# A fused attention and feed-forward block: another order of the steady steps on all five engines, with the second transpose of the normalised rows behind two groups of the fourth layer

## The chip, the cores and the metric

The kernel runs on one core of one Trainium2 chip. The time is device microseconds of that core for one execution of the whole program. The kernel before takes 1775.59 us (median of 3 runs, 1774.92 to 1776.16).

## The reference

For 64 rows of 128 tokens and 256 features, one decoder block with gates is computed:

```
x = x + tanh(g_xattn) * (softmax(causal(q k^T / sqrt(16))) v  -> concat -> Wo, + bo)     q from layernorm(x), k and v from ctx, 16 heads of 16
x = x + tanh(g_ffn) * ffn(layernorm(x))
ffn(x): h = silu(x w1^T s1) * (x w2^T s2);  h = gelu(h h1^T s);  h = gelu(h h2^T s);  out = h w3^T s3
```

The hidden width is 1024, the hidden weights are ternary (-1, 0, 1) with one scale for each output feature.

## The kernel before

Two rows (256 tokens) make a block; there are 32 blocks. The attention of a block runs beside the feed-forward part of the block before it. All weights stay in SBUF. The layers' products are taken in the type fp32r. Each activation is split into a high part (rounded to that type) and a low part (the rest), and both parts are multiplied with the same weights; that is why almost every tile passes ScalarE (ACT, which rounds or applies the function), then VectorE (DVE) or GpSimd (POOL), which subtracts.

The order of the work is written out by hand as one list of steps, `ORDER` (line 42). Each engine walks the same list (its `body`, inside a hardware loop over the blocks) and emits only the steps that are its own; a step with `+` belongs to the next block's attention. So the list sets the order on each engine, and semaphores alone set the order between engines. `PROLOGUE` (line 34) comes ahead of the first steady pass, `LAST` (line 54) is the feed-forward part of the last block. There are 31 steady passes.

The steps that the change and the prediction speak of:

- PE: `L1.k` to `L3.k` are the groups of eight matmuls of the first three layers (lines 1056 to 1094), `L4.k` a quarter of the fourth layer, eight matmuls into one bank for both rows (lines 1110 to 1125). `Q`, `K`, `V` and `O` are projections (`project`, line 968), `S.t` scores of four heads (line 998), `PV.t` probabilities times values (line 1010). `To.k` transposes the attention's heads of one row, `X2.k` the normalised rows `x2n` (line 1145), each two transposes.
- ACT: `e.t` exponentials (line 867), `a1` tanh, `a2` and `a3` gelu (line 884), `h` rounding to `ha`; `to`, `x2`, `q`, `k` and `v` copy or round what PE left (`x2` at line 944 writes `x2T_hi`).
- DVE: `s.t` mask (line 651), `m.t` maximum, `g` and `f` the silu product (lines 680 and 687), `b2` and `b3` sums of the two halves (line 698), `w3.p` the low parts of the last hidden layer (line 704), `nh` sums of the heads (line 668), `o.k` the residual with the statistics of the second norm (lines 785 to 793), `n2.k` the normalised row (line 799), `x2` the low part `x2T_lo` (line 804), `y` the scaled output (line 770).
- POOL: `i.t` shift of the maximum, `p.t` the two parts of the probabilities, `l` and `w2` low parts (lines 548 and 553), `nm` division of the heads (line 526), `n2` and `st` the inverse roots, `rx`, `z`, `v`.
- SP issues the DMAs, in list order: `lx`, `lt`, `lc` and `lr` load x, x transposed (`xT`), the context and the residual; `qw`, `kw`, `qr` and `kr` write the parts of queries and keys to DRAM and read them back in another layout (four loads for each row); `D.t` transposes probabilities by DMA (line 400); `mv` copies x1 for the block before (line 409), `sy` stores the output.

`L1.0` waits until both rows of `x2T_lo` are there (line 1061), `X2.k` waits for `x2n` (line 1143), `n2.k` on DVE for POOL's inverse root, that for `o.k`, and that for PE's `O.k`. `L4.k` waits for `w3.k` (line 1116). `Q` waits for the load of `xT` (line 980). `lr` waits for `x1` of both rows (line 361), and the other loads of the next block stand behind it on SP.

```
for kind, k, ahead in table(n):
    blk = n + ahead
...
    if kind == "L1" and ffn_on:
        use = ffn_bank(j, k)
        before_ffn(pe, j, k)
        if k == 0:
            wait(pe, x2lo_ready, ROWS * j + ROWS)
```

Of the kernel before, what the change touches and what calls it, by code (L numbers as in the profile page):

```python
# [28 lines left out]
def steps(text):  # L29
    return [(step.rstrip("+").split(".")[0], int((step.rstrip("+") + ".0").split(".")[1]), int(step[-1] == "+"))  # L30
            for step in text.split()]
# [8 lines left out]
    X2.0 X2.1 v+ m.0+ to.1 i.0+ o.1 x2.0 kr.1+ n2.1 rx+ S.1+ lr+ x2.1 s.1+ e.0+ qr.1+ m.1+  # L40
""")
ORDER = steps("""
    L1.0 i.1 S.2 L1.1 L1.2 s.2 Q.0+ g.0 p.0 L1.3 l.0 lt+ L1.4 a1.0 a1.1 lc+ S.3 S.4 f.0 e.1 p.1 a1.2 l.1 L1.5 lx+
    D.0 h.0 l.2 g.1 L1.6 S.5 l.3 h.1 l.4 D.1 l.5 l.6 l.7 a1.3 f.1 g.2 a1.4 i.2 L1.7 i.3 f.2 h.2 i.4 g.3 f.3 g.4 p.2
    K+ w2.0 h.3 s.3 PV.0 PV.1 f.4 i.5 g.5 f.5 a1.5 L2.0 kw+ L2.1 g.6 L2.2 f.6 g.7 h.4 L2.3 f.7 L2.4 L2.5 a1.6 q.0+
    S.6 S.7 m.2 L2.6 L2.7 p.3 Q.1+ m.3 h.5 w2.1 D.2 D.3 a1.7 PV.2 PV.3 s.4 h.6 m.4 L3.0 L3.1 b2.0 k+ h.7 e.2 nh.0
    s.5 w2.2 e.3 L3.2 e.4 a2.0 To.0 a2.1 a2.2 e.5 b2.1 a2.3 a2.4 p.4 m.5 b2.2 b2.3 L3.3 w2.3 b2.4 s.6 s.7 PV.4 b2.5
    w2.4 w2.5 b2.6 w2.6 b2.7 w2.7 a2.5 a2.6 PV.5 O.0 m.6 m.7 i.6 L3.4 L3.5 nh.1 p.5 kr.0+ D.4 b3.0 nm.0 nm.1 a2.7
    q.1+ st+ b3.1 b3.2 e.6 L3.6 nh.2 PV.6 to.0 PV.7 o.0 V+ b3.3 w3.0 i.7 To.1 w3.1 e.7 D.5 mv b3.4 L3.7 a3.0 a3.1
    b3.5 a3.2 nh.3 qw+ O.1 L4.0 S.0+ D.6 b3.6 L4.1 p.6 a3.3 p.7 S.1+ nm.2 n2.0 nm.3 w3.2 a3.4 a3.5 v+ D.7 b3.7 a3.6  # L50
    kr.1+ X2.0 to.1 sy o.1 s.0+ n2.1 w3.3 a3.7 m.0+ x2.0 qr.0+ qr.1+ i.0+ X2.1 x2.1 rx+ e.0+ L4.2 y.0 z.0 z.1
    L4.3 s.1+ m.1+ lr+
""")
LAST = steps("""
    L1.0 mv a1.0 L1.1 g.0 f.0 a1.1 L1.2 h.0 a1.2 g.1 f.1 l.0 L1.3 h.1 a1.3 g.2 f.2 l.1 sy L1.4 h.2 a1.4 g.3 f.3 l.2
# [1172 lines left out]
```

## Time and profile before

| | |
|---|---|
| median of 3 runs | 1775.59 us |
| the profiled execution | 1775.41 us |
| its span, first to last instruction | 1773.3 us |
| granted TensorE clock, mean | 0.985 |
| PE, PEld | 1715.1 us (97%), 1471.3 us (83%) |
| DVE, ACT, POOL | 1317.5 us (74%), 1313.8 us (74%), 1092.5 us (62%) |
| chain that ended last | PE 89%, DVE 3%, issue 2%, ACT 1%, POOL 1% |

PE is the row of the matmuls, PEld that of the weight loads, which overlap the matmuls. The matmuls are pipelined and their ends are modelled, so starts say more than ends. The chain is followed back from the last instruction to what released each one.

### The profile page before, as it was taken

The numbers are of one execution on the slowest core, as the hardware profiler recorded it, in microseconds if no ns is written. First come the engines' busy times: TensorE is split into PE (matmuls) and PEld (weight loads), VectorE is DVE, ScalarE is ACT, GpSimd is POOL, SyncE is SP. The second block draws the span as 40 slices with busy tenths as digits, with TensorE's granted clock in tenths as the row PEclk, the third lists the DMA queues.
The fourth block names the chain that finished last, engine by engine and source line by source line (L and its number), as shares of the span: only waits on it lengthen the run. The fifth ranks groups of instructions, "written<-read, shape, count | busy, mean of one in ns | idle before, by whom it ended". The sixth has DMA issues, their size and how long they took to land.

```text
span 1773.3 us, 39570 instructions
## 1 busy us (share of the span) xinstructions
PE 1715.1 (97%) x11078; PEld 1471.3 (83%) x11078; DVE 1317.5 (74%) x2774; ACT 1313.8 (74%) x3022; POOL 1092.5 (62%) x1645
## 2 busy tenths in 40 slices
PE   4599999999999999999999999999999999999999
PEld 3488888888888888888888888888888888888878
DVE  4777877777777777777777777777777777777765
ACT  3677777777777778777778777778777778777774
POOL 3567556567656567656567656667656667656652
PEclk8599999999999999999999999999999999999999
DMA  8544444544444544444444444444444544444420
GB/s 299 186 123 119 124 136 136 142 119 118 121 133 136 142 124 115 123 130 136 142 128 115 118 130 136 142 130 114 116 133 133 145 131 115 115 133 130 131 55 19
DMA packets 362539, 229.29 MB, mean 129 GB/s; under 512 B 274704, under 2 KB 332304, under 8 KB 360976
## 3 DMA queue, kind: packets, MB, share of 16 engines
q1 hardware_dynamic: 360352, 217.14, 44.3%
q10 hardware_dynamic: 2160, 11.81, 1.7%
q8 instruction: 14, 0.23, 0.1%
q14 instruction: 13, 0.11, 0.0%
HBM read 113.53 MB, written 41.94 MB: 88 GB/s over the span
## 4 chain that ended last, share of the span: by engine, by line
PE 89%; DVE 3%; issue 2%; ACT 1%; POOL 1%; DVEq 0%; POOLq 0%; ACTq 0%
PE ffn L1031 68%; PE work L971 12%; PE pv L1022 3%; PE s_bank L1006 2%; PE work L1145 2%; DVE x L785 1%; DVE x2n L799 1%; DVE stats L788 1%; PE s_bank L1031 1%; PE work L1031 1%; ACT probs L871 0%; DVE moments L791 0%; PE pv L1031 0%; DVEq L262 0%; POOL hb L553 0%
## 5 line engine op out<-in xcount | busy, mean ns | idle before, releaser
L1031 PE MATMUL ffn<-hb,W 128*128 128x512 f32 x2008 | 495.3, 399 | 0.4 <-POOL hb L553 0.3
L1031 PE MATMUL ffn<-ha,W 128*128 128x512 f32 x2008 | 470.1, 391 | 0.3 <-POOL ha L548 0.3
L698 DVE TENSOR_REDUCE full<-ffn 128x256 f32<-128x512 f32 x502 | 342.5, 687 | 168.7 <-PE ffn L1031 164.3
L1031 PEld LDWEIGHTS ffn<-ha,W 128*128 128x128 f32 x2008 | 370.8, 188 | 77.5 <-POOL ha L548 0.7
L1031 PEld LDWEIGHTS ffn<-hb,W 128*128 128x128 f32 x2008 | 367.7, 188 | 79.6 <-POOL hb L553 7.3
L871 ACT ACTIVATE probs<-probs,exp_bias 128x128 f32<-128x128 f32 x1024 | 320.8, 390 | 41.8 <-POOL exp_bias L516 40.7
L508 POOL TENSOR_TENSOR p_parts<-probs,p_parts 128x512 f16<-128x512 f32 x256 | 298.5, 1166 | 20.5
L553 POOL TENSOR_TENSOR hb<-full,hb 128x256 fp32r<-128x256 f32 x256 | 187.4, 737 | 111.8 <-ACT full L889 103.8
L889 ACT ACTIVATE full<-full,cols 128x256 f32<-128x256 f32 x512 | 253.1, 494 | 0.0
L1031 PE MATMUL ffn<-x2T_hi,W 128*128 128x256 f32 x1004 | 251.8, 287 | 1.2 <-DVE full L691 0.6
L1031 PE MATMUL ffn<-x2T_lo,W 128*128 128x256 f32 x1004 | 248.2, 283 | 0.0
L658 DVE SCALAR_TENSOR_TENSOR probs<-s_bank,rstd,causal 128x512 f32<-128x512 f32 x256 | 188.3, 746 | 45.2 <-PE s_bank L1006 41.9
L548 POOL TENSOR_TENSOR ha<-full,ha 128x256 fp32r<-128x256 f32 x256 | 184.0, 737 | 39.9 <-ACT ha L903 36.2
L1031 PEld LDWEIGHTS ffn<-x2T_hi,W 128*128 128x128 f32 x1004 | 193.0, 192 | 7.6 <-DVE full L691 6.7
L1031 PEld LDWEIGHTS ffn<-x2T_lo,W 128*128 128x128 f32 x1004 | 193.2, 192 | 0.0
L888 ACT ACTIVATE ha<-full,cols 128x256 fp32r<-128x256 f32 x256 | 128.5, 502 | 86.0 <-DVE full L698 85.7
L506 POOL CAST p_parts<-probs 128x512 f16<-128x512 f32 x256 | 158.2, 618 | 45.6 <-ACT probs L871 45.3
L666 DVE TENSOR_REDUCE negmax<-probs 128x4 f32<-128x512 f32 x256 | 168.7, 680 | 2.2
L912 ACT ACTIVATE full<-ffn,half_s 128x256 f32<-128x256 f32 x251 | 117.8, 470 | 65.0 <-PE ffn L1031 37.2
L1031 PE MATMUL ffn<-W,ha 128*128 128x256 f32 x992 | 142.0, 291 | 0.0
L526 POOL TENSOR_TENSOR heads<-head_sum,rden 128x128 f32<-128x128 f32 x128 | 52.4, 421 | 142.4 <-DVE head_sum L677 142.4
L888 ACT ACTIVATE hb<-full,cols 128x256 fp32r<-128x256 f32 x256 | 127.6, 498 | 8.1 <-DVE full L698 7.3
(126 smaller groups left out, 2502.5 us busy)
## 6 DMA issues: line engine op xcount, KB each, us to landing
k<-k_saved SPq DMA_DIRECT2D x256, 128.0 KB, 2.7
q<-q_saved SPq DMA_DIRECT2D x256, 128.0 KB, 2.8
k_saved<-k_parts SPq DMA_DIRECT2D x32, 512.0 KB, 2.9
q_saved<-q_parts SPq DMA_DIRECT2D x32, 512.0 KB, 2.9
wnat<-in_ffn_w ACTq DMA_DIRECT2D x11, 1024.0 KB, 6.2
xT<-in_x_T SPq DMA_DIRECT2D x32, 256.0 KB, 3.2
cT<-in_ctx_T SPq DMA_DIRECT2D x32, 256.0 KB, 3.4
x_in<-in_x SPq DMA_DIRECT2D x32, 256.0 KB, 3.6
```

The costliest lines, as they stand in the source:

```text
L506: pool.tensor_copy(p_parts[:, t % 2, 0], probs[:, t % PSLOTS]).then_inc(p_hi_ready, 1)
L508: pool.tensor_tensor(p_parts[:, t % 2, 1], probs[:, t % PSLOTS], p_parts[:, t % 2, 0], ALU.subtract)\
L548: pool.tensor_tensor(ha_lo[:, k], full[:, k % 4], ha_hi[:, k], ALU.subtract)\
L553: pool.tensor_tensor(hb_lo[:, k], full[:, k % 4], hb_hi[:, k], ALU.subtract)\
L658: dve.scalar_tensor_tensor(probs[:, slot], s_bank[t % SBANKS][:].rearrange("p (h t) -> p h t", h=4), rstd[:, t // QROW:t // QROW + 1], cau ...
L666: dve.tensor_reduce(negmax[:, slot], probs[:, slot], AX_X, ALU.max, negate=True).then_inc(max_ready, 1)
L698: dve.tensor_reduce(full[:, m % 4], src[:].rearrange("p (a t) -> p t a", a=2), AX_X, ALU.add).then_inc(done, 1)
L871: last = act.activation(probs[:, slot, h], probs[:, slot, h], ACT.Exp, bias=exp_bias[:, slot, h:h + 1])
L888: act.activation(hi[:, m], f, ACT.Gelu, scale=scales[:, m:m + 1]).then_inc(hi_sem, 1)
L889: act.activation(f, f, ACT.Gelu, scale=scales[:, m:m + 1]).then_inc(hi_sem, 1)
L971: last = pe.matmul(dst, lhsT(kt), rhs(kt), start=kt == 0, stop=kt == KE - 1)
L1031: return pe.matmul(dst, w, h, **flags)
```

## The change

Only the list `ORDER` is replaced. It holds the same 223 steps in another order; `PROLOGUE`, `LAST` and all functions stay.

```
 ORDER = steps("""
-    L1.0 i.1 S.2 L1.1 L1.2 s.2 Q.0+ g.0 p.0 L1.3 l.0 lt+ L1.4 a1.0 a1.1 lc+ S.3 S.4 f.0 e.1 p.1 a1.2 l.1 L1.5 lx+
-    D.0 h.0 l.2 g.1 L1.6 S.5 l.3 h.1 l.4 D.1 l.5 l.6 l.7 a1.3 f.1 g.2 a1.4 i.2 L1.7 i.3 f.2 h.2 i.4 g.3 f.3 g.4 p.2
-    K+ w2.0 h.3 s.3 PV.0 PV.1 f.4 i.5 g.5 f.5 a1.5 L2.0 kw+ L2.1 g.6 L2.2 f.6 g.7 h.4 L2.3 f.7 L2.4 L2.5 a1.6 q.0+
-    S.6 S.7 m.2 L2.6 L2.7 p.3 Q.1+ m.3 h.5 w2.1 D.2 D.3 a1.7 PV.2 PV.3 s.4 h.6 m.4 L3.0 L3.1 b2.0 k+ h.7 e.2 nh.0
-    s.5 w2.2 e.3 L3.2 e.4 a2.0 To.0 a2.1 a2.2 e.5 b2.1 a2.3 a2.4 p.4 m.5 b2.2 b2.3 L3.3 w2.3 b2.4 s.6 s.7 PV.4 b2.5
-    w2.4 w2.5 b2.6 w2.6 b2.7 w2.7 a2.5 a2.6 PV.5 O.0 m.6 m.7 i.6 L3.4 L3.5 nh.1 p.5 kr.0+ D.4 b3.0 nm.0 nm.1 a2.7
-    q.1+ st+ b3.1 b3.2 e.6 L3.6 nh.2 PV.6 to.0 PV.7 o.0 V+ b3.3 w3.0 i.7 To.1 w3.1 e.7 D.5 mv b3.4 L3.7 a3.0 a3.1
-    b3.5 a3.2 nh.3 qw+ O.1 L4.0 S.0+ D.6 b3.6 L4.1 p.6 a3.3 p.7 S.1+ nm.2 n2.0 nm.3 w3.2 a3.4 a3.5 v+ D.7 b3.7 a3.6
-    kr.1+ X2.0 to.1 sy o.1 s.0+ n2.1 w3.3 a3.7 m.0+ x2.0 qr.0+ qr.1+ i.0+ X2.1 x2.1 rx+ e.0+ L4.2 y.0 z.0 z.1
-    L4.3 s.1+ m.1+ lr+
+    i.1 s.2 p.0 a1.0 L1.0 S.2 lx+ g.0 L1.1 Q.0+ L1.2 L1.3 l.0 L1.4 S.3 lc+ lt+ p.1 f.0 a1.1 S.4 l.1 g.1 e.1 D.0 l.2
+    l.3 L1.5 h.0 a1.2 a1.3 D.1 l.4 h.1 l.5 l.6 i.2 a1.4 f.1 l.7 i.3 L1.6 g.2 kw+ f.2 g.3 L1.7 f.3 K+ PV.0 g.4 h.2
+    s.3 f.4 PV.1 h.3 a1.5 L2.0 i.4 g.5 f.5 g.6 f.6 S.5 L2.1 L2.2 p.2 D.2 L2.3 h.4 g.7 S.6 p.3 L2.4 a1.6 w2.0 f.7 m.2
+    i.5 S.7 L2.5 s.4 m.3 D.3 h.5 L2.6 q.0+ a1.7 h.6 L2.7 m.4 b2.0 w2.1 k+ p.4 w2.2 Q.1+ h.7 e.2 PV.2 PV.3 e.3 L3.0
+    e.4 nm.0 a2.0 L3.1 a2.1 L3.2 a2.2 s.5 m.5 w2.3 e.5 b2.1 nh.0 b2.2 To.0 s.6 w2.4 b2.3 PV.4 a2.3 b2.4 m.6 s.7 w2.5
+    L3.3 w2.6 a2.4 PV.5 b2.5 b2.6 w2.7 m.7 b2.7 a2.5 O.0 D.4 i.6 nh.1 kr.0+ a2.6 p.5 L3.4 L3.5 b3.0 nm.1 a2.7 q.1+
+    st+ b3.1 b3.2 L3.6 e.6 PV.6 e.7 PV.7 V+ to.0 nh.2 b3.3 w3.0 To.1 o.0 b3.4 a3.0 i.7 w3.1 p.6 b3.5 L3.7 p.7 D.5
+    a3.1 b3.6 a3.2 qw+ nh.3 sy a3.3 O.1 mv w3.2 D.6 a3.4 a3.5 n2.0 a3.6 D.7 nm.2 S.0+ nm.3 kr.1+ L4.0 qr.0+ S.1+ v+
+    b3.7 X2.0 qr.1+ o.1 w3.3 to.1 s.0+ n2.1 m.0+ L4.1 L4.2 a3.7 x2.0 lr+ x2.1 i.0+ y s.1+ rx+ X2.1 z.0 m.1+ L4.3 z.1
+    e.0+
 """)
```

Read out for single engines, the parts that move most are these (before, then after):

```
PE    ... L1.2 Q.0+ L1.3 ...                 ... Q.0+ L1.2 L1.3 ...
PE    ... L1.6 S.5 L1.7 ... L2.5 S.6 S.7 L2.6    ... L2.0 S.5 L2.1 L2.2 L2.3 S.6 L2.4 S.7 L2.5
PE    ... To.0 L3.3 PV.4 PV.5 O.0            ... To.0 PV.4 L3.3 PV.5 O.0
PE    O.1 L4.0 S.0+ L4.1 S.1+ X2.0 X2.1 L4.2 L4.3      O.1 S.0+ L4.0 S.1+ X2.0 L4.1 L4.2 X2.1 L4.3
DVE   nh.3 b3.6 n2.0 w3.2 v b3.7 o.1 s.0+ n2.1 w3.3 m.0+ x2.0 x2.1 y.0      b3.6 nh.3 w3.2 n2.0 v b3.7 o.1 w3.3 s.0+ n2.1 m.0+ x2.0 x2.1 y.0
ACT   e.6 to.0 e.7 a3.0                      e.6 e.7 to.0 a3.0
POOL  nm.2 n2.0 nm.3                         n2.0 nm.2 nm.3
SP    lt lc lx D.0 ... kr.0 D.4 D.5 mv qw D.6 D.7 kr.1 sy qr.0 qr.1 lr       lx lc lt D.0 ... D.4 kr.0 D.5 qw sy mv D.6 D.7 kr.1 qr.0 qr.1 lr
```

## Rows read from the trace of the kernel before

In a timeline the columns are: start in us from the span's start, length in us, engine, line, operation, output and inputs, shapes, the number of instructions merged into the row, and in brackets the idle time before it and what ended it.

**Rows 1.** The windows view of one steady pass: instructions in brackets, clock, DMA share, GB/s.

```profile
934.94:987.96 53.02, 52.81 (x347) 45.45 (x346) 40.20 (x86) 40.41 (x95) 33.83 (x52) 1.00 0.46 128
```

**Rows 2.** The waits of PE: us in total, times, longest.

```profile
PE work L1145 <- DVE x2n L799: 8.6, 31, 2.2
```

**Rows 3.** The timeline of PE, from To.1 to the next pass's L1.0.

```profile
979.83 0.38 PE L1145 MATMUL work<-ident,heads 128*128 128x128 f32 x2
979.97 2.09 PE L1031 MATMUL ffn<-hb,W 128*128 128x512 f32 x8
981.90 1.08 PE L971 MATMUL work<-aw,oT 128*128 128x256 f32 x4
982.63 1.30 PE L1031 MATMUL ffn<-W,ha 128*128 128x256 f32 x8
983.77 0.40 PE L1006 MATMUL s_bank<-k,q 128*128 128x256 f32 x2
...
985.21 0.38 PE L1145 MATMUL work<-ident,x2n 128*128 128x128 f32 x2
985.80 0.41 PE L1145 MATMUL work<-ident,x2n 128*128 128x128 f32 x2 [0.20 <-DVE x2n L799]
985.96 2.16 PE L1031 MATMUL ffn<-W,ha 128*128 128x256 f32 x16
987.96 0.28 PE L1031 MATMUL ffn<-x2T_hi,W 128*128 128x256 f32 x1
```

**Rows 4.** The timeline of DVE in the same stretch, o.1 to x2.

```profile
983.10 0.48 DVE L785 SCALAR_TENSOR_TENSOR x<-work,gates,xres 128x256 f32<-128x256 f32 x1 [0.25 <-PE work L971]
...
984.31 0.15 DVE L793 TENSOR_SCALAR var_eps<-moments 128x1 f32<-128x1 f32 x1
984.58 0.75 DVE L658 SCALAR_TENSOR_TENSOR probs<-s_bank,rstd,causal 128x512 f32<-128x512 f32 x1
985.24 0.40 DVE L799 TENSOR_SCALAR x2n<-x,moments,rstd 128x256 f32<-128x256 f32 x1
985.56 0.69 DVE L704 TENSOR_TENSOR ha<-full,ha 128x512 fp32r<-128x512 f32 x1
986.17 0.68 DVE L666 TENSOR_REDUCE negmax<-probs 128x4 f32<-128x512 f32 x1
986.76 0.74 DVE L804 TENSOR_TENSOR x2T_lo<-work,x2T_hi 128x256 fp32r<-128x256 f32 x2
```

**Rows 5.** The timeline of ACT, the rounding behind X2.1.

```profile
986.24 0.38 ACT L944 ACTIVATE x2T_hi<-work 128x256 fp32r<-128x256 f32 x1 [0.23 <-PE work L1145]
```

**Rows 6.** The timeline of all engines where L1.3 begins.

```profile
938.36 0.48 DVE L691 SCALAR_TENSOR_TENSOR full<-ffn,half_s,full 128x256 f32<-128x256 f32 x1
...
938.90 0.19 PEld L1031 LDWEIGHTS ffn<-x2T_hi,W 128*128 128x128 f32 x1 [0.21 <-DVE full L691]
...
939.00 0.19 PEld L1031 LDWEIGHTS ffn<-x2T_lo,W 128*128 128x128 f32 x1
939.12 0.28 PE L1031 MATMUL ffn<-x2T_lo,W 128*128 128x256 f32 x1
```

**Rows 7.** The timeline of POOL, nm.3.

```profile
978.93 0.40 POOL L526 TENSOR_TENSOR heads<-head_sum,rden 128x128 f32<-128x128 f32 x1 [4.45 <-DVE head_sum L677]
```

**Rows 8.** The timeline of SP: D.4 and D.5, kr.1, sy, lr, the third load.

```profile
963.07 4.90 SPq L405 DMA_TRANSPOSE pT<-p_parts  x2
...
974.40 2.51 SPq L396 DMA_DIRECT2D k<-k_saved  x4
977.29 0.40 SPq L417 DMA_DIRECT2D out<-y  x1
...
983.74 0.40 SPq L362 DMA_DIRECT2D xres<-in_x  x1
...
986.01 0.38 SPq L352 DMA_DIRECT2D x_in<-in_x  x1
```

**Rows 9.** The DMA issues: engine, count, KB each, median us to landing.

```profile
x_in<-in_x SPq DMA_DIRECT2D x32, 256.0 KB, 3.6
```

## The prediction

> **What bounds the kernel now.** I read the windows of one steady block first, then the waits, then the timelines of the stretch where PE waits. One pass of the steady table takes 53.02 us, and PE is busy for 52.81 of them at full granted clock [rows 1]; the other engines have 12 us or more to spare. So PE sets the pace, 31 passes long, and an order can only take away time in which PE stands still, or add some. The waits view has one PE wait that comes every pass: the second transpose of `x2n`, X2.1, 31 times, 8.6 us in all [rows 2]. That view counts from modelled ends; I go by starts. X2.0 starts at 985.21 and X2.1 at 985.80, 0.59 later, where the two transposes of To.1 take 0.14 (979.83 to 979.97) [rows 3]. X2.1 thus stands still for 0.45 a pass, 13.9 us in 31, and that bounds what can be had: 0.8%. The reason is in the DVE timeline: x2n.1 (line 799, 985.24) stands behind the mask s.0 (984.58) and ends at 985.64, and X2.1 starts 0.15 later [rows 3, 4].
>
> **What the change does not do.** The multiset of steps is the same on every engine, so no instruction is added or removed. ScalarE's sequence of exp/tanh against gelu steps changes table six times a pass in both orders; that part of the description is priced at nothing. It moves things, and what counts is PE's tail from O.1 to the next L1.0, 981.90 to 987.96, 6.06 us [rows 3].
>
> **The tail, old and new.** Old order: O.1 L4.0 S.0 L4.1 S.1 X2.0 X2.1 L4.2 L4.3. By starts: O.1 0.73; L4.0 1.14; S.0, L4.1 and S.1 1.44 together, which is 12 matmuls of 0.12, so a group of eight is 0.96 and an S 0.24; X2.0 0.59; X2.1 0.16; L4.2 and L4.3 2.00 [rows 3]. New: O.1 S.0 L4.0 S.1 X2.0 L4.1 L4.2 X2.1 L4.3. I leave the 0.18 that the first group behind O.1 costs where it is, and charge 1.04 for the first group behind a transpose (2.00 less 0.96): 0.73 + 0.24 + 1.14 + 0.24 + 0.14 + 2.00 + 0.14 + 1.04 = 5.67. Without any wait the tail is 0.39 shorter, and X2.1 comes 4.49 after O.1's start instead of 3.90.
>
> Is x2n.1 there by then? o.1 starts 1.20 behind O.1 and its last part ends at 984.46, +2.56 [rows 4]. DVE now runs w3.3 ahead of s.0 and x2n.1. Its input, the last gelu, hangs on b3.7, which DVE does ahead of o.1, so it doesn't wait. Start to start, w3.3 takes 0.61 and s.0 0.66; x2n.1 then starts at about +3.77, ends at +4.17, and X2.1 may start at +4.32: 0.17 ahead of need. w3.3 ends near +3.2, and L4.3 needs it at +4.6. The old wait goes.
>
> **What is late next: L1.0.** It waits for both halves of x2T_lo. In the old order two groups, 2.00, lay between X2.1 and L1.0; now one does. Behind X2.1 come the rounding on ACT, 0.44 later and 0.38 long [rows 5], and the subtraction on DVE: the two take 0.74 together, so 0.41 alone with the overlap [rows 4], 0.04 for the hand-over. DVE has finished m.0 and x2.0 by then (about +5.1) and is free. So x2T_lo is complete 1.27 behind X2.1's start. The nearest row of a wait of this sort is L1.3: f.0 (line 691) starts at 938.36, takes 0.48, and the weight load that waited for it starts at 938.90, 0.06 later [rows 6]. L1.0's weight load can thus start at +1.33. Unhindered its matmul would start at 0.14 + 1.04 = +1.18, and its load 0.12 ahead of that, as the loads of 939.00 and the matmul of 939.12 stand to each other [rows 6]: +1.06. The wait is 0.27 if the load has to wait, 0.15 if only the matmul does. I take 0.24, near the upper end, because the row of L1.3 shows the load itself idle for 0.21 until f.0 was done.
>
> The Trainium skill ("TensorE: Matmul & The Clock Gate", section on the array of 16 sub-arrays) says that PE's queue is a partial reorder window that can pull weight loads ahead of matmuls in flight. By that rule L1.0's wait would be the smaller one; the row of L1.3 speaks against it for a load that carries the wait itself.
>
> **Other moves.** S.5 to S.7 go in between L2 groups one by one, PV.4 goes ahead of L3.3, Q.0 ahead of L1.2. Each adds or removes a switch of the kind of matmul; the two switches in rows 3 cost 0.08 (behind a transpose) and 0.18 (behind O.1). I bound these together by -0.05 and +0.18 and take +0.07, nearer to the cheap switch. nh.3 goes behind b3.6 on DVE, 0.6 to 0.7 later by the reduction's length; nm.3 behind it now ends at 979.33 [rows 7], but b3.6 also starts earlier now, right behind L3.6, so nm.3 ends some 0.3 later: To.1 at 979.83 keeps about 0.1 to 0.2. Cover gone would cost 0.1. nm.2 stands behind n2.0 on POOL, but nm.3 is still the last to come. On ACT, to.0 stands behind e.7, which no longer waits for To.0; O.0 comes three steps later. On ACT and DVE the rest moves within idle time.
>
> **The DMA queue.** kr.0 goes behind D.4: D.4 begins at 963.07, D.4 and D.5 issue within 4.90, and four issues like kr.0's take 2.51 [rows 8], so behind D.4's own issue (a good 1.2) D.5 stands at about 967, where it stood for p.5's split anyway; its cover until PV.5 is To.0, PV.4 and the whole of L3.3, and without that cover PV.5 would wait some tenths. The store sy and mv go between qw and D.6; D.6 waits for p.6's split in any case, and L3.4 to L3.6 lie between it and PV.6. sy no longer stands between kr.1 and qr.0, which saves its issue (977.29, 0.40 long) [rows 8], so that qr.0 comes earlier, as S.0 does by 1.1. mv must land ahead of o.0, which now stands behind b3.3 and w3.0, so later. The loads for the next block turn round: lx, lc, lt instead of lt, lc, lx. Their start hangs on o.1's x1 (983.58; the load of xres is issued at 983.74) [rows 4, 8]. So xT, which Q.0 needs, becomes the third: issued at 986.01 and, with the median 3.6 of the load that was third, landed at 989.61, 1.65 behind L1.0 [rows 8, 9]. Q.0 comes two groups of L1 and one S behind L1.0 in the new order, 2.16 (it was 3.12). L1.0 itself is now 5.91 behind O.1 instead of 6.06, so the margin is 0.51 - 0.15 = 0.36. I price it at nothing, with 0 and +0.3 a pass as ends.
>
> **The sum.** -0.39 + 0.24 + 0.07 = -0.08 a pass, 31 times: -2.5 us. The profiled execution took 1775.41 us (its span 1773.3 and 2.1 around it), 0.2 under the median of the runs, so I forecast 1772.9 us. Prologue and last block keep their tables.
>
> **Rivals.** (1) L1.0 hardly waits. For it: x2.1 on ACT and DVE stand free, and if only the matmul waits while its weight load runs ahead, the wait is 0.15. By that the sum is -0.17 a pass, 1770.1; with no wait and +0.05 of switches it is -0.34, -10.5 us, 1764.9. The first of the two, with 0.08 as the row of L1.3 speaks against it, is also what the Trainium skill's rule named above would make of it; the second has 0.10. Against it: the chain of 1.27 is made of measured lengths and is longer than 1.06 however it is cut. Chance 0.18 together.
> (2) Slower: Q.0 waits for xT. The mechanism is the one of the DMA queue: one more load's issue and landing in front of PE. It decides when the third load takes more than about 3.95 us from issue to landing, where its median is 3.6; at 4.3 Q.0 would wait 0.34 a pass, +10.5, 1783; at 4.1 it is +0.15 a pass, +4.7 on top of -2.5, 1777.6. For it: it is the third of three loads in a burst, and nothing holds PE's next work back from it. Against it: xT has long rows, and qr.0 and qr.1 are out of the way earlier. Chance 0.17.
> (3) The change does nothing: as the wait only moves from X2.1 to L1.0, a few hundredths more for To.1, L1.7 or the switches bring the sum to zero: 1775. Chance 0.10.
>
> **How the numbers follow.** The forecast, that the wait moves from X2.1 to L1.0 and shrinks, has 0.55; its own range, by its bounds (-0.39 + 0.15 - 0.05 to -0.39 + 0.27 + 0.18, so -0.29 to +0.06 a pass), is 1766.4 to 1777.3. Faster or slower is counted from 0.2%, 3.5 us, about what a measurement of this kernel can tell from no change. Of the forecast's 0.55, 0.18 lies beyond -3.5 us and 0.02 beyond +3.5. With rival 1 faster has 0.36; slower is 0.15 of rival 2, 0.02 of the forecast and 0.03 of rival 3, 0.20; 0.44 is left for the same. The range 1765 to 1780 leaves out the outermost of rival 1 and the worse half of rival 2.
>
> **What would show it.** In the changed profile the wait of X2.1 on x2n is gone from the waits, and a wait of PE or of its weight loads on x2T_lo (line 804) stands there some 31 times with 0.1 to 0.3 us; a pass takes 52.9. If that wait is missing and a pass takes 52.7 or less, rival 1 is right. If PE's line 971 waits for xT by DMA in most passes, rival 2 is. A wait of To.1 on heads (line 526) would show that the margin there was read too wide.

## The result, and the profile after

The changed kernel takes 1781.44 us (median of 8 runs, 1778.76 to 1783.61) against 1775.26 us of the kernel before beside it (8 runs, 1773.34 to 1776.70): 1.0034 times the time before, 95% interval 1.0025 to 1.0043, 6.2 us slower. The forecast was 1772.9 in a range of 1765 to 1780, so it lies outside and on the wrong side. The profiled execution took 1779.53 us, its span is 1777.5 us, 4.2 more than before.

The windows view of one steady pass (PE, PEld, DVE, ACT, POOL busy, clock, DMA share, GB/s) answers to [rows 1]:

```profile
938.22:991.27 53.05, 52.95 (x346) 45.72 (x345) 40.51 (x86) 40.46 (x95) 35.24 (x52) 1.00 0.46 127
```

A steady pass takes 53.05 where it took 53.02. The forecast was 52.9. By the starts of L1.0, the mean of passes 3 to 30 is 53.05 after and 53.02 before. POOL is busy for 1.41 us more in a pass of the same instructions. The waits answer to [rows 2] (us in total, times, longest):

```profile
PEld ffn L1031 <- DVE x2T_lo L804: 6.3, 30, 0.8
PE work L1145 <- DVE x2n L799: 2.2, 1, 2.2
PE work L1145 <- POOL heads L526: 4.2, 4, 1.9
PE work L971 <- DMA xT<-in_x_T: 5.1, 2, 3.2
```

The wait for `x2n` is gone from the steady passes (31 times before, once now) and a wait of L1.0's weight load on `x2T_lo` has come, as forecast. Two rows have grown that were not forecast to: To.1's waits for `heads` (2.6 us and twice in the kernel before), and Q.0's for `xT` (2.8 us and once before). Of the two more waits for `heads` one stands in the first steady pass (0.2 us) and one in the second (0.8 us); what To.1 loses in the later passes is shorter than this view lists and is read from starts below. The timeline of PE from To.1 to the next L1.0 answers to [rows 3]:

```profile
983.46 0.41 PE L1145 MATMUL work<-ident,heads 128*128 128x128 f32 x2
983.62 2.08 PE L1031 MATMUL ffn<-hb,W 128*128 128x512 f32 x8
985.54 1.02 PE L971 MATMUL work<-aw,oT 128*128 128x256 f32 x4
986.21 0.59 PE L1006 MATMUL s_bank<-k,q 128*128 128x256 f32 x2
986.63 1.11 PE L1031 MATMUL ffn<-W,ha 128*128 128x256 f32 x8
987.58 0.40 PE L1006 MATMUL s_bank<-k,q 128*128 128x256 f32 x2
987.82 0.38 PE L1145 MATMUL work<-ident,x2n 128*128 128x128 f32 x2
987.96 2.16 PE L1031 MATMUL ffn<-W,ha 128*128 128x256 f32 x16
989.96 0.38 PE L1145 MATMUL work<-ident,x2n 128*128 128x128 f32 x2
990.09 1.19 PE L1031 MATMUL ffn<-W,ha 128*128 128x256 f32 x8
991.27 0.39 PE L1031 MATMUL ffn<-x2T_hi,W 128*128 128x256 f32 x1
991.49 0.28 PE L1031 MATMUL ffn<-x2T_lo,W 128*128 128x256 f32 x1
```

From O.1 to L1.0 it is 985.54 to 991.27, 5.73 us: 0.33 less than before, and 0.18 less than the 5.67 + 0.24 of the sum. X2.0 is followed after 0.14, X2.1 after 0.13. The chain behind X2.1 in the timelines of DVE, ACT and the weight loads (the first rows answer to [rows 4], the ACT row to [rows 5], the last to [rows 6]):

```profile
987.99 0.69 DVE L704 TENSOR_TENSOR ha<-full,ha 128x512 fp32r<-128x512 f32 x1
988.60 0.75 DVE L658 SCALAR_TENSOR_TENSOR probs<-s_bank,rstd,causal 128x512 f32<-128x512 f32 x1
989.26 0.41 DVE L799 TENSOR_SCALAR x2n<-x,moments,rstd 128x256 f32<-128x256 f32 x1
990.37 0.38 ACT L944 ACTIVATE x2T_hi<-work 128x256 fp32r<-128x256 f32 x1 [1.75 <-PE work L1145]
990.79 0.42 DVE L804 TENSOR_TENSOR x2T_lo<-work,x2T_hi 128x256 fp32r<-128x256 f32 x1 [0.20 <-ACT x2T_hi L944]
991.27 0.19 PEld L1031 LDWEIGHTS ffn<-x2T_hi,W 128*128 128x128 f32 x1 [0.19 <-DVE x2T_lo L804]
```

x2n.1 ends at 989.67, 4.13 behind O.1 (forecast 4.17), so X2.1 at 989.96 is not held up. `x2T_lo` is whole at 991.21, 1.25 behind X2.1 (forecast 1.27), and L1.0's weight load and first matmul start at 991.27, 1.31 behind X2.1. So far the prediction holds. What it lacks stands just ahead of this stretch, around nm.3 (all engines, answers to [rows 7]):

```profile
982.37 0.68 DVE L704 TENSOR_TENSOR ha<-full,ha 128x512 fp32r<-128x512 f32 x1
982.53 0.78 POOL L526 TENSOR_TENSOR heads<-head_sum,rden 128x128 f32<-128x128 f32 x1 [2.67 <-DVE head_sum L677]
...
983.42 0.20 PEld L1145 LDWEIGHTS work<-ident,heads 128*128 128x128 f32 x2 [0.47 <-issue]
```

nm.3 takes 0.78 us where it took 0.40, while DVE runs w3.2 (line 704) beside it. It ends at 983.31 and To.1 starts 0.15 later, at 983.46: 45.24 behind the pass's L1.0, where it was 44.89. The view calls the idle time of the weight load "issue"; it ends when the heads are there. The mean lengths of steps in passes 3 to 30 (start to start) say what that is worth: V and To.1 together grew from 1.95 to 2.24, **+0.29 a pass**, about what the new tail gave.

The other loss stands in the first steady pass, which takes 58.62 us after and 54.12 before, in one profiled execution of each. Windows of 3 us from its L1.0 on, after:

```profile
83.01:86.01 3.00, 3.00 (x14) 3.00 (x15) 1.75 (x3) 1.12 (x4) 1.80 (x4) 0.50 0.39 118
86.01:89.01 3.00, 1.21 (x6) 0.91 (x5) 2.00 (x5) 1.76 (x6) 0.39 (x1) 0.50 1.03 304
89.01:92.01 3.00, 2.92 (x10) 2.59 (x11) 0.00 (x0) 0.18 (x1) 2.44 (x3) 0.50 0.11 24
92.01:95.01 3.00, 3.00 (x25) 3.00 (x25) 1.72 (x4) 1.65 (x5) 0.50 (x1) 0.95 0.39 87
```

The same of the kernel before:

```profile
85.66:88.66 3.00, 3.00 (x14) 3.00 (x15) 1.75 (x3) 1.12 (x4) 2.09 (x4) 0.50 0.65 171
88.66:91.66 3.00, 3.00 (x24) 2.89 (x24) 2.21 (x6) 2.24 (x8) 0.40 (x1) 1.00 0.89 259
91.66:94.66 3.00, 3.00 (x28) 3.00 (x27) 2.60 (x7) 1.93 (x6) 2.78 (x4) 1.00 0.09 20
```

Both begin with the granted clock at 0.50, the lower of its two levels (1.2 GHz). Before, PE stays busy and the clock is at 1.00 from the second window. After, PE is busy for 1.21 of the second 3 us, and the clock stays at 0.50 for two windows more. In these 9 us there are 30 matmuls instead of 66. What it waits for stands in the timeline: the issue of the load on SP (answers to [rows 8]), and Q.0's first matmul on PE, with its idle time in brackets:

```profile
85.29 0.35 SPq L357 DMA_DIRECT2D xT<-in_x_T  x1
...
89.09 2.05 PE L971 MATMUL work<-xT,aw 128*128 128x256 f32 x4 [1.88 <-DMA xT<-in_x_T]
```

In the first pass the loads come much later against L1.0 than in a steady one: xT is issued 2.28 us behind L1.0 here. In the steady pass above it is issued at 989.65, ahead of L1.0. The DMA issues show that this third load, now xT, lands after a median of 3.5 us (it answers to [rows 9]), and no steady pass waits for it:

```profile
xT<-in_x_T SPq DMA_DIRECT2D x32, 256.0 KB, 3.5
```

The 4.2 us by which the spans differ are put together thus: prologue up to the first L1.0 -2.65, first pass +4.50, second +0.97, passes 3 to 30 +0.9, the end +0.46. The first of these is no effect of the change: `PROLOGUE` is the same in every kernel here, and over the profiled executions of all runs the first L1.0 starts anywhere from 82.71 to 86.11.

### The profile page after: what moved, and what is told of

It reads as the page before. It is cut to its first block, busy times and chain, and to the rows that moved or that the text cites. A ratio compares the mean times of both kernels' runs of the same rounds, so it can differ in the third digit from the quotient of the medians.

```text
span 1777.5 us, 39541 instructions
## 1 busy us (share of the span) xinstructions
PE 1718.8 (97%) x11078; PEld 1479.7 (83%) x11078; DVE 1326.2 (75%) x2774; ACT 1316.6 (74%) x3022; POOL 1134.9 (64%) x1645
## 4 chain that ended last, share of the span: by engine, by line
PE 92%; DMA 2%; SPq 2%; DVE 1%; issue 1%; ACT 1%; POOL 1%; DVEq 0%; ACTq 0%; POOLq 0%
PE ffn L1031 70%; PE work L971 12%; PE s_bank L1006 3%; PE pv L1022 3%; PE work L1145 2%; PE s_bank L1031 1%; SPq L392 1%; DMA xT<-in_x_T 1%; DMA x_prev<-x 1%; PE work L1031 1%; SPq L396 0%; DMA q_saved<-q_parts 0%; DMA aw<-in_attn_w 0%; SPq L405 0%; ACT probs L871 0%
## 5 line engine op out<-in xcount | busy, mean ns | idle before, releaser
L1031 PE MATMUL ffn<-ha,W 128*128 128x512 f32 x2008 | 481.4, 392 | 0.6 <-POOL ha L548 0.6
L1031 PE MATMUL ffn<-x2T_hi,W 128*128 128x256 f32 x1004 | 257.0, 294 | 0.9 <-DVE x2T_lo L804 0.5
L666 DVE TENSOR_REDUCE negmax<-probs 128x4 f32<-128x512 f32 x256 | 173.7, 679 | 2.2
L1031 PE MATMUL ffn<-W,ha 128*128 128x256 f32 x992 | 137.8, 287 | 0.0
L567 POOL TENSOR_TENSOR rstd<-var_eps,minus_half 128x1 f32<-128x1 f32 x64 | 47.7, 745 | 135.2 <-DVE var_eps L793 135.2
```

The lines of the kernel that those rows point to most:

```text
L666: dve.tensor_reduce(negmax[:, slot], probs[:, slot], AX_X, ALU.max, negate=True).then_inc(max_ready, 1)
L1031: return pe.matmul(dst, w, h, **flags)
```

## The experiments

The theory after the result: the steady passes lose at To.1 because w3.2 slows nm.3, and the first pass loses because Q.0 meets xT late at the low clock. The rivals: the loss is spread over the steady passes, or To.1's wait comes from the later place of nh.3 alone, or from PE's own order.

Each kernel was timed in five rounds against the kernel before, 1774.71 (first four), 1774.60 (next four) and 1773.98 us (last four). "Pass" is the mean of passes 3 to 30 and "first" the first pass, both by the starts of L1.0 in one profiled execution. The ratio rests on all runs and differs by up to 0.0009 from the quotient of the two medians.

| | median us | ratio [95% interval] | pass | first |
|---|---|---|---|---|
| before | 1775.26 | 1 | 53.02 | 54.12 |
| changed | 1781.44 | 1.0034 [1.0025, 1.0043] | 53.05 | 58.62 |
| e1_first_pass | 1776.56 | 1.0012 [1.0003, 1.0021] | 53.04 | 54.23 |
| e2_loads | 1777.56 | 1.0015 [1.0006, 1.0024] | 53.04 | 55.75 |
| e3_w32_later | 1772.62 | 0.9985 [0.9976, 0.9994] | 52.80 | 58.09 |
| e4_nh3_first | 1771.15 | 0.9983 [0.9974, 0.9992] | 52.79 | 56.35 |
| e5_tail | 1777.53 | 1.0017 [1.0007, 1.0026] | 52.94 | 57.91 |
| e6_all | 1763.46 | 0.9946 [0.9932, 0.9959] | 52.65 | 55.33 |
| e7_q0_on_before | 1777.75 | 1.0023 [1.0013, 1.0032] | 53.02 | 58.10 |
| e8_tail_on_before | 1767.71 | 0.9964 [0.9951, 0.9978] | 52.77 | 54.19 |
| e9_q0_only | 1774.90 | 1.0008 [0.9999, 1.0016] | 53.01 | 54.55 |
| e10_loads_only | 1775.30 | 1.0006 [0.9998, 1.0015] | 53.01 | 55.05 |
| e11_dve_on_before | 1784.06 | 1.0054 [1.0040, 1.0067] | 53.26 | 55.77 |
| e12_w32_beside_nm3 | 1775.19 | 1.0008 [0.9998, 1.0018] | 53.02 | 55.38 |

**Parts of the change undone.** e1 walks the old list in the first pass alone:

```
+FIRST = steps(""" ...the list of before... """)
-            return ORDER
+            return FIRST if isinstance(n, int) and n == 1 else ORDER
```

> The first steady pass alone keeps the order of before; passes 2 to 31 have the new one. Theory A (the loss is made in the first pass, where Q.0 comes earlier and xT is loaded third, 58.6 us against 54.1): the first pass falls to about 54 to 55 us, the others stay at 53.05, and the time is some 4 to 5 us under the changed kernel, 0.5 to 2 us over the one before. Rival B (the steady passes or the place of the code lose it): the time stays within 1.5 us of the changed kernel.

The first pass is back at 54.23, and 3.9 us of the 6.2 go (0.22% of 1775): most of the loss lies there. e2 turns only the loads back:

```
-SP lx+ lc+ lt+
+SP lt+ lc+ lx+
```

> The new order, with the three loads in the old sequence: xT first, then the context, then x. Theory A1 (the load that became third is what Q.0 waits for in the first pass): xT is issued 1.0 us earlier in that pass, the wait of PE's line 971 on xT falls from 2.8 us to about 1.7, the first pass to 57.5 us or less, total 1 to 2 us under the changed kernel. Rival A2 (it is Q.0's earlier place in PE's order alone): no change of more than 0.5 us. In the steady passes neither expects a difference.

It takes more than was expected off the first pass (2.9 of the 4.5 us). In its trace Q.0 doesn't wait for xT at all; the 1.6 us that are left lie within the spread of first passes without such a wait (54.12 to 55.77, see the last section), so they can't be called a price of Q.0's place. e3 and e4 turn to the steady passes; each moves one step of DVE:

```
 e3  -DVE w3.2 n2.0            e4  -DVE b3.6 nh.3
     +DVE n2.0 w3.2                +DVE nh.3 b3.6
```

> The new order, with the low part w3.2 behind the normalised row n2.0 on VectorE, so that it no longer runs beside nm.3 on GpSimd. Theory C (GpSimd's nm.3 takes 0.78 instead of 0.40 us because VectorE's subtraction of two SBUF tiles runs at the same time): nm.3 takes 0.40, To.1 waits 0.0 to 0.05 instead of 0.27 a pass, a pass takes 52.8, the time is 7 to 9 us under the changed kernel. Rival D (nm.3 is late because nh.3 stands behind the sum b3.6): nm.3 starts at the same time and To.1's wait stays at 0.2 or more.

> The new order, with the head sums nh.3 ahead of the sum b3.6 on VectorE again, as before the change; w3.2 stays directly behind b3.6. Theory C and rival D both expect To.1's wait to go (nm.3 runs 0.6 earlier and beside b3.6, which reads PSUM): a pass of 52.8, 7 to 9 us under the changed kernel, nm.3 at 0.40 by theory C. If the time gained there is given back (a later wait, O.1 or L1.0), it stays within 2 us of the changed kernel.

Either move takes 0.25 off a pass and To.1's wait is gone (V back at 1.81 from 2.07), by two different means. In e4 nm.3 still stands behind nh.3, starts 0.25 earlier than in the changed kernel, and its length is back at 0.40 because the reduction b3.6 now runs beside it; in e3 it starts as late as in the changed kernel but without w3.2 next to it. DVE and POOL in e3:

```profile
980.69 0.41 DVE L799 TENSOR_SCALAR x2n<-x,moments,rstd 128x256 f32<-128x256 f32 x1
980.86 0.50 POOL L526 TENSOR_TENSOR heads<-head_sum,rden 128x128 f32<-128x128 f32 x1 [2.66 <-DVE head_sum L677]
981.01 0.89 DVE L704 TENSOR_TENSOR ha<-full,ha 128x512 fp32r<-128x512 f32 x1
```

nm.3 ends after 0.50. Now w3.2, which starts second, takes 0.89 instead of 0.68. So each of the two can slow the other, and the one that comes second carries most of it; what makes up nm.3's own 0.10 over 0.40 (x2n's instruction runs beside its start) is not told apart. nm.3 starts as late here as in the changed kernel, 44.31 behind L1.0, and To.1 doesn't wait: rival D, the later place of nh.3 by itself, is out. That e3 and e4 beat the kernel before also shows that the new tail is a gain by itself.

**The tail.** e5 starts from the changed kernel, e8 from the kernel before:

```
 e5  -PE  S.0+ L4.0 S.1+ X2.0 L4.1 L4.2 X2.1 L4.3      e8  -PE  O.1 L4.0 S.0+ L4.1 S.1+ X2.0 X2.1 L4.2 L4.3
     +PE  S.0+ L4.0 X2.0 L4.1 L4.2 X2.1 S.1+ L4.3          +PE  O.1 L4.0 S.0+ S.1+ X2.0 L4.1 L4.2 X2.1 L4.3
     -DVE w3.3 s.0+ n2.1                                   -DVE s.0+ n2.1 w3.3
     +DVE s.0+ n2.1 w3.3                                   +DVE w3.3 s.0+ n2.1
```

> The changed kernel with two moves at the end of the pass: PE takes the fourth-layer groups and switches of S.1 behind X2.1 instead of ahead of it, and DVE runs the subtraction of w3.3 behind n2.1 instead of ahead. Theory: L1.0's weight load waits for the second half of x2T_lo since the last subtractions and the evictions stand close ahead of it; with more of PE's work between X2.1 and L1.0 that wait (0.31 us a pass) falls to about 0.03, X2.1 keeps standing without a wait, and a steady pass falls from 53.05 to about 52.8 us: about 7 us under the changed kernel, near 1774. Rival: x2n's second half comes late for the earlier X2.1, or w3.3 late for L4.3, the wait only moves, and the pass stays at 53.0 or above: 1780 to 1782.

> The kernel before with the tail of the change alone: the second transpose follows two fourth-layer groups on PE, and w3.3 stands ahead of s.0 on DVE. By the tail term of the sum (X2.1's wait of 0.45 goes, L1.0's load waits some 0.24 to 0.31 instead): a steady pass of 52.9 us, 0.1 less than before, about 3 us off, near 1772. Rival, that L1.0's wait eats all of it: 53.0 and no change. A second rival, that w3.3 ahead of s.0 makes the mean and the eviction late: over 53.1, 3 us or more over the kernel before.

e8 gains more than was expected: 0.245 a pass, 6.9 us. Its steps give the account: X2.0 and X2.1 take 0.48 less, L4.3 and L1.0 0.32 more, L4.1 and L4.2 together the same, Q.0 and L1.3 0.07 less. Its waits are those that were forecast, and the third row tells of the 0.07:

```profile
PEld ffn L1031 <- DVE x2T_lo L804: 6.4, 30, 0.9
PE work L1145 <- DVE x2n L799: 2.4, 1, 2.4
PEld ffn L1031 <- DVE full L691: 0.5, 1, 0.5
```

In the kernel before, the third is the wait of L1.3's weight load on f.0 that [rows 6] show, in almost every pass:

```profile
PEld ffn L1031 <- DVE full L691: 6.7, 29, 0.9
```

In e8 f.0 ends 3.75 behind L1.0 instead of 3.90 (mean of passes 3 to 30), and L1.3's load no longer waits for it.

e5 misses: a pass falls by 0.11, not 0.25 to 0.28. Of the 0.31 that I had counted as L1.0's wait, 0.08 is the price of the first group behind a transpose, which S.1 now pays (0.24 to 0.32), and 0.10 stays between L1.0's first two matmuls (L1.0 takes 1.06 as in the changed kernel).

**The first pass, on the kernel before.** e7 takes both moves, e9 and e10 one each:

```
 e7 and e9   -PE L1.1 L1.2 Q.0+ L1.3      e7 and e10  -SP lt+ lc+ lx+
             +PE L1.1 Q.0+ L1.2 L1.3                  +SP lx+ lc+ lt+
```

> The kernel before with one part of the change alone: Q.0 stands ahead of L1.2, and the loads go x, c, then xT. If the first pass is lost because Q.0 is reached before xT has landed while the granted clock is still low: first pass 57 to 58.6 us instead of 54.1, steady passes as before at 53.0, 3 to 4.5 us over the kernel before, near 1778.5. Rival, that the first pass was lost elsewhere (the tail or the tables): no change, within 1 us of the kernel before.

> The kernel before with Q.0 ahead of L1.2 and the loads left in their old order (xT first). Theory: in the first pass the loads are issued about 1.0 us behind L1.0 instead of ahead of it, xT lands near 3.6 behind L1.0, and Q.0, one group earlier and at the half clock, meets it late by 0.3 to 0.6: first pass 55 to 56 us, 1 to 2 us over the kernel before; steady passes 53.0. Rival, that the place of Q.0 alone makes the loss whatever the order of the loads: first pass 57 or more, 3 us or more over the kernel before.

> The kernel before with the loads in the order x, c, xT, and Q.0 left behind L1.2. Theory: xT is issued 2.3 us behind the first L1.0 and lands near 5.9, where Q.0 is due at 4.4: it waits 1 to 2 us and the clock comes up later too: first pass 56 to 57.5 us, 2 to 3 us over the kernel before; steady passes 53.0. Rival, that the order of the loads costs nothing unless Q.0 is also moved up: first pass 54.1 to 54.5 and no change.

e7 makes the long first pass without anything else of the change, +3.98 us by the trace and +3.2 by the medians, and its steady passes are those of before. Alone, the two moves cost 0.4 (e9) and 0.9 us (e10) in the first pass of their traces. The windows of the first 9 us tell why. e7:

```profile
84.37:87.37 3.00, 3.00 (x14) 3.00 (x15) 1.89 (x3) 1.13 (x4) 2.24 (x4) 0.53 0.59 166
87.37:90.37 3.00, 0.92 (x6) 0.74 (x5) 1.86 (x5) 1.64 (x5) 0.40 (x1) 0.90 1.00 276
90.37:93.37 3.00, 3.00 (x14) 2.90 (x15) 0.00 (x0) 0.19 (x1) 0.00 (x0) 0.67 0.11 24
```

e10:

```profile
84.97:88.00 3.03, 3.03 (x14) 3.03 (x15) 1.78 (x3) 1.12 (x4) 2.05 (x4) 0.51 0.58 175
88.00:91.00 3.00, 2.27 (x17) 2.05 (x17) 2.23 (x6) 2.28 (x8) 0.36 (x1) 1.00 0.95 265
91.00:94.00 3.00, 3.00 (x26) 2.95 (x25) 1.64 (x5) 1.39 (x5) 2.82 (x4) 1.00 0.01 1
```

In e10 PE stands for 0.73 us and the clock is at 1.00 when it goes on. In e7 it stands for 2.08 us, and the clock, which had risen (0.90), falls to 0.67 in the next window: behind a wait of 2 us lies work at the lower clock that makes the loss 4 in this execution. That second half is not fixed. In e4, which has both moves too, Q.0 waits 1.58 us, the clock is up when PE goes on, and the first pass takes 56.35:

```profile
88.71:91.71 3.00, 3.00 (x24) 2.90 (x24) 0.59 (x2) 0.83 (x3) 2.44 (x3) 1.00 0.05 10
```

The wait itself is much the same in all five traces with both moves: 1.88 (changed), 1.65 (e3), 1.58 (e4), 1.84 (e5) and 2.08 us (e7), against 0.27 in e9, 0.73 in e10 and none in the kernel before. So the two moves together make a wait that is longer than the sum of what each makes alone, and what the clock adds to it differs from execution to execution. By the medians the two single moves come to 0.9 and 1.3 us, both within their uncertainty; the intervals of the times don't tell whether they are worth less together than e7. e9 and e10 both fell short of what was expected of them.

**nm.3, on the kernel before.** e11 makes the moves of DVE and POOL around To.1, e12 puts w3.2 beside nm.3 without delaying it:

```
 e11  -DVE  nh.3 b3.6 n2.0 w3.2       e12  -DVE nh.3 b3.6 n2.0 w3.2
      +DVE  b3.6 nh.3 w3.2 n2.0            +DVE nh.3 w3.2 b3.6 n2.0
      -POOL nm.2 n2.0 nm.3
      +POOL n2.0 nm.2 nm.3
```

> The kernel before with the moves on DVE and POOL around To.1 alone: nh.3 behind b3.6, w3.2 ahead of n2.0, and POOL's nm.2 behind n2.0. Theory: nm.3 starts 0.3 us later and takes 0.78 instead of 0.40 beside w3.2; it ends 0.7 later, past the margin of To.1 (0.35 to 0.5), and each pass is 0.25 to 0.3 longer: 53.3 us, 8 us over the kernel before, near 1783. Rival, that the wait of To.1 in the changed kernel comes from what PE did ahead of it: nm.3 stays within the margin, 53.0 to 53.05, and no change.

> The kernel before with one move on DVE: w3.2 directly behind nh.3, so that it runs beside nm.3, which starts no later than before. Theory of the shared port: nm.3 takes 0.7 to 0.8 us instead of 0.40, ends near To.1's start, and a pass grows by 0.1 at most (53.0 to 53.1, within 3 us of the kernel before): the stretch alone stays nearly inside the margin, the stretch and the later start together go past it. Rival, that nm.3 was long in the changed kernel for another reason, such as its place behind n2.0 and nm.2: it takes 0.40 to 0.45 here.

e11 takes 53.26 a pass and is 10.1 us slower than the kernel before by the medians (9.6 by the ratio), 2 more than was expected; in the profiled execution 1.65 of that is its first pass. PE's order is that of before here, so the rival that PE's own order makes To.1's wait is out. In e12 nm.3 is long as well, with its old place in POOL's order:

```profile
980.64 0.68 DVE L704 TENSOR_TENSOR ha<-full,ha 128x512 fp32r<-128x512 f32 x1
980.80 0.78 POOL L526 TENSOR_TENSOR heads<-head_sum,rden 128x128 f32<-128x128 f32 x1 [4.45 <-DVE head_sum L677]
...
981.73 0.41 PE L1145 MATMUL work<-ident,heads 128*128 128x128 f32 x2
```

It ends 0.15 ahead of To.1, and a pass takes 53.02: the stretch alone just fits. With the later start of 0.32 on top it doesn't.

**All together.** e6 is the changed kernel with Q.0 behind L1.2, the loads of before, and the edits of e4 and e5 (nh.3 is a step of DVE, not of POOL as the expectation has it):

```
-PE  L1.1 Q.0+ L1.2                   -DVE b3.6 nh.3
+PE  L1.1 L1.2 Q.0+                   +DVE nh.3 b3.6
-SP  lx+ lc+ lt+                      (PE and DVE in the tail as in e5)
+SP  lt+ lc+ lx+
```

> The changed kernel with all that the first four runs and the tail point to: Q.0 behind L1.2, the loads in the order before for that place, nh.3 ahead of b3.6 on POOL, S.1 behind X2.1 and w3.3 behind n2.1. Theory: the savings lie at different places of the pass and add up: To.1's wait (0.29) and L1.0's (0.28) go, a steady pass comes to 52.5 to 52.6 us, the first pass to about 54: 1760 to 1763, under both kernels. Rival: the waits shift to the next buffer that is late, a pass stays at 52.8 or above, and the time is 1768 or more.

It takes 1763.46 us, 0.54% less than the kernel before and 1.0% less than the changed one (1763.46 by 1781.44), slightly over what was expected, as e5's share was smaller; its profiled first pass took 55.33 us where about 54 was expected. A pass, with PE's busy time the same as its length:

```profile
928.10:980.75 52.65, 52.65 (x347) 45.68 (x345) 40.39 (x86) 40.34 (x95) 34.37 (x52) 1.00 0.46 129
```

## Why the prediction was wrong

**The tail held.** X2.1's wait of 0.45 went, `x2T_lo` came 1.25 behind X2.1 (1.27), and L4.3 with L1.0 grew to 2.24 from the 2.00 charged, a wait of 0.24 as priced. In e8, where the tail stands alone, the steps up to L1.0's end are 0.15 shorter, the sum's -0.39 + 0.24; another 0.07 comes at Q.0 and L1.3, which I had not counted although [rows 6] show the wait of L1.3's load that goes, so the tail is worth 0.245. Rival 1, that L1.0 hardly waits, is out: its load waits 30 times. By the rule that the Trainium skill ("TensorE: Matmul & The Clock Gate", section on the array of 16 sub-arrays) gives for PE's queue, loads can be pulled ahead; this load, which carries the wait itself, was not: it starts at 991.27, 0.06 behind `x2T_lo`, as the row of L1.3 had said.

**The margin of To.1 failed.** "nm.3 ends some 0.3 later: To.1 keeps about 0.1 to 0.2" is the step that cost the sign of the steady passes. The prediction moved nm.3 by 0.3, which is right (its start went from 43.99 to 44.31 behind L1.0), and kept its 0.40, which is wrong: 0.78 with w3.2 beside it. It also compared nm.3's end with To.1's start and left out the 0.15 between them, so that of its 0.1 to 0.2 hardly 0.05 was there. nm.3 is later by 0.32 + 0.38 = 0.70, To.1's margin was 0.35 (979.33 and 0.15 to 979.83) and PE itself comes some 0.06 later there: the rest, 0.29 a pass, is To.1's wait. e11 has the same 0.29 at V and To.1, and O.1 gives 0.06 of it back. "Cover gone would cost 0.1" was the term that was mis-sized, as it priced the old length.

**The first pass was not looked at.** The sum took 31 equal passes and put Q.0's wait for xT at nothing in all of them. "xT becomes the third: 1.65 behind L1.0" and the margin of 0.36 were worked out from a steady pass, where they held; the loads of the first pass stand behind the prologue's reads of the queries (issued from 83.14 to 85.59), and a view of that pass would have shown xT issued 1.01 behind L1.0 even as the first load (86.67 against 85.66). Rival 2 had the mechanism, Q.0 waiting for xT, but put it into every pass and made it depend on a load of over 3.95 us; it came in one pass, at 3.8 us from issue to Q.0's start, for 3.2 us by e7's medians. The clock behind the wait was no part of the prediction at all.

**The other switches** were priced at +0.07. By the passes, the change's +0.03 less e8 (-0.245), e11 (+0.243) and e7 (0.00) leaves +0.03, within the bounds given. The three parts give -6.9 + 10.1 + 3.2 = +6.4 us by their medians, the change is +6.2; by the recorded ratios it is -6.4 + 9.6 + 4.1 = +7.3 against +6.0, within their intervals. So these three make up the change, with the reserve that e11's profiled execution carries about 1.6 us of a first pass that its edit does not touch. Of the 8.5 us between the forecast and the result, about 3.4 lie in the steady passes (+0.03 where -0.08 was forecast, 31 times) and 3.9 in the first pass, by e1; most of the rest is the second pass (0.97).

**Open** stays why the second pass loses 0.97 us. V takes longer there than in later passes (2.77 against 2.07), even with the old first pass (e1: 2.57): To.1 waits longer for `heads`, as nm.3 starts 45.12 behind L1.0 instead of 44.28 in a later pass, and DVE has no idle time ahead of nh.3 there. With nh.3 ahead of b3.6 (e4, e6) V is at 1.81 in the second pass too. What holds DVE up in that pass no run told.

## What to carry to other kernels

When a hand-written order is changed, give each moved instruction the length that it has beside its new neighbour, not the one of the old trace: a neighbour on another engine can double it (here 0.40 to 0.78 us, GpSimd beside a VectorE subtraction of two SBUF tiles), and a margin is counted down to the follower's own start-up (here 0.15 us). Work out the first pass apart from the steady ones, from its own rows. And try the parts of a reordering alone: here one part gave 6.9 us, and two others together took more than that.

## What the runs showed of the hardware

**POOL beside DVE.** Line 526 (`heads`) in the views of lines, before:

```profile
L526 POOL TENSOR_TENSOR heads<-head_sum,rden 128x128 f32<-128x128 f32 x128 | 52.4, 421 | 142.4 <-DVE head_sum L677 142.4
L567 POOL TENSOR_TENSOR rstd<-var_eps,minus_half 128x1 f32<-128x1 f32 x64 | 34.6, 541 | 70.9 <-DVE var_eps L793 70.9
```

and after:

```profile
L526 POOL TENSOR_TENSOR heads<-head_sum,rden 128x128 f32<-128x128 f32 x128 | 80.6, 630 | 82.8 <-DVE head_sum L677 82.8
L567 POOL TENSOR_TENSOR rstd<-var_eps,minus_half 128x1 f32<-128x1 f32 x64 | 47.7, 745 | 135.2 <-DVE var_eps L793 135.2
```

The same instructions take 630 instead of 421 ns and 745 instead of 541 ns on average (the last number ahead of the second bar is the mean). Where DVE's subtraction of two SBUF tiles (line 704) started just ahead of them, nm.3 takes 0.78 us and n2.1's instruction (line 567) 0.97 instead of 0.54; beside the reduction of one tile (line 698) nm.3 takes 0.40. In the changed kernel, in e11 and in e12 nm.3 ends 0.26 behind the end of a subtraction that started 0.16 ahead of it; in e3, where nm.3 started 0.15 ahead, the subtraction took 0.89. The Trainium skill ("GPSIMD Engine Reference", section on specifications; "SBUF — State Buffer", section on the two separate sides) says that GpSimd shares its SBUF interfaces with VectorE, that VectorE instructions with two SBUF inputs contend for them, and that the one that starts first keeps the port for its whole length while the other is blocked. The order of who is slowed agrees with that in these runs; a block of the whole instruction is not shown, since the 0.26 that nm.3 still takes behind the subtraction is less than its 0.40. The same 0.13 to 0.14 is missing at n2.1's instruction, which ends 0.41 behind w3.3 and takes 0.54 without it.

**The clock in the first pass.** It comes up at different times in executions with the same work: in e12, whose edit lies far behind, the first 3 us have 0.50 and the next 3 us 0.54 although PE is busy throughout, and the first pass takes 55.38 instead of 54.12. First passes without a wait of Q.0 lie between 54.12 and 55.77 (before, e1, e2, e6, e8, e11, e12), those of the five traces with both moves between 56.35 and 58.62. So a difference of about 1.6 us without a wait, or 2.3 with one, proves nothing in single traces. The two groups don't overlap, and the medians of e7 and e1 (3.2 us more than before, 3.9 less than the changed kernel by the ratios) say the same.
